# Attention stage of a graph-attention and expert-FFN kernel: order of the weight loads and roundings, and the gate's product on ScalarE

### What is the reference?

```python
# attention, on the normalised x
Wh = einsum('bnd,df->bnf', layernorm(x), W)
e = (Wh @ a1)[:, :, None] + (Wh @ a2)[:, None, :]
e = where(e > 0, e, 0.2 * e) + log(adj + 1e-6)
x = x + einsum('bij,bjf->bif', softmax(e), Wh)
# FFN, on the normalised x; the gate depends on the mean over graphs
n = layernorm(x)
w = softmax(mean(n, axis=0) @ Wr + br)
h = relu(bn1(einsum('bfd,edh->bfeh', n, W1) + b1))
h = relu(bn2(einsum('bfeh,ehk->bfek', h, W2) + b2))
y = einsum('bfeh,ehd->bfed', h, Wo) + bo
out = x + einsum('bfed,fe->bfd', y, w)
```

### What does the change do?

In the queue's step, the loads of W1 and W2 move from the end to the head. On ACT, W2's rounding (w_hi) moves from ahead of the exponential to behind the copy of the means. ACT takes over the product of the two high graphs for the gate, as two activations between s_sb and the exponential, one step later than GpSimd made it; GpSimd keeps the add, at the head of its step. GpSimd also does the work on the weights (sums, low parts) ahead of rstd_1 of the next group instead of behind it.

```diff
--- before.py
+++ after.py
@@ -339,6 +339,18 @@
 
                 def step(g, layer):
                     p = g[1]
+                    if layer == 1 and p == 0:
+                        e = g[0] - K0
+                        sp.wait_ge(wq_done, e + 1)
+                        w1_halves = w1[e].rearrange("(c p) (m n) -> c p m n", p=P, n=P)
+                        sp.dma_start(w_stage[:, 0:Q + 1:Q, :], w1_halves[0]).then_inc(w_loaded, 16)
+                        sp.dma_start(w_stage[:, 2:5:2, :], w1_halves[1]).then_inc(w_loaded, 16)
+                    if layer == 2:
+                        i = second(g)
+                        sp.wait_ge(wq_done, E + 1)
+                        sp.wait_ge(w_done, i + 1)
+                        sp.dma_start(w_half[p].rearrange("p (c n) -> p c n", c=C),
+                                     w2[i].rearrange("(c p) n -> p c n", p=P)).then_inc(w2_loaded[p], 16)
                     if exists(ago(g, -2)):
                         load_x(ago(g, -2))
                     b = ago(g, 3)
@@ -353,18 +365,6 @@
                     if exists(g):
                         wait(sp, p_done, num(g) - 1)
                         sp.dma_start(adj_sb[p][:, :, :], adj_g[num(g)]).then_inc(adj_loaded[p], 16)
-                    if layer == 1 and p == 0:
-                        e = g[0] - K0
-                        sp.wait_ge(wq_done, e + 1)
-                        w1_halves = w1[e].rearrange("(c p) (m n) -> c p m n", p=P, n=P)
-                        sp.dma_start(w_stage[:, 0:Q + 1:Q, :], w1_halves[0]).then_inc(w_loaded, 16)
-                        sp.dma_start(w_stage[:, 2:5:2, :], w1_halves[1]).then_inc(w_loaded, 16)
-                    if layer == 2:
-                        i = second(g)
-                        sp.wait_ge(wq_done, E + 1)
-                        sp.wait_ge(w_done, i + 1)
-                        sp.dma_start(w_half[p].rearrange("p (c n) -> p c n", c=C),
-                                     w2[i].rearrange("(c p) n -> p c n", p=P)).then_inc(w2_loaded[p], 16)
                     if is_step(g, 2 * K0 - 1):
                         sp.wait_ge(x1_stored[0], 16)
                         load_x1(sp, 0)
@@ -424,6 +424,12 @@
                 def step(g, layer):
                     if is_step(g, BN_STEP):
                         batch_norm_constants()
+                    h = ago(g, 4)
+                    if exists(h) and not is_step(h, G - 2) and not is_step(h, G - 1):
+                        pool.wait_ge(x1s_high_done, num(h) + 1)
+                        wait(pool, acc_high_done, num(h))
+                        nc.gpsimd.tensor_tensor(acc[:, HB:, :], acc[:, HB:, :], x1s_high[:, :, :],
+                                                ALU.add).then_inc(acc_high_done, 1)
                     t = ago(g, 3)
                     if exists(t) and not is_step(t, G - 1):
 
@@ -436,18 +442,6 @@
                         nc.gpsimd.tensor_tensor(rstd_all[:, num(t), :], ve2[:, :], minus_half[:, 0:GB],
                                                 ALU.pow).then_inc(rstd2_done, 1)
                         pool.wait_ge(rstd2_done, num(t) + 1)
-                    if exists(t) and not is_step(t, G - 2) and not is_step(t, G - 1):
-
-                        wait(pool, acc_high_done, num(t))
-                        nc.gpsimd.tensor_tensor(x1s_high[:, :, :], x1[p][:, HB:, :],
-                                                rstd_all[:, num(t), HB:, None].to_broadcast([P, HB, D]),
-                                                ALU.mult).then_inc(x1s_high_done, 1)
-                        pool.wait_ge(x1s_high_done, num(t) + 1)
-                        nc.gpsimd.tensor_tensor(acc[:, HB:, :], acc[:, HB:, :], x1s_high[:, :, :],
-                                                ALU.add).then_inc(acc_high_done, 1)
-                    nxt = ago(g, -1)
-                    if exists(nxt):
-                        rstd_1(nxt)
                     if layer == 1 and g[1] == 0:
                         e = g[0] - K0
                         ws = w_stage
@@ -473,6 +467,9 @@
                                                 w_half[g[1]],
                                                 w_hi[:, i, :, :].rearrange("p c n -> p (c n)").bitcast(F32),
                                                 ALU.subtract).then_inc(w_done, 1)
+                    nxt = ago(g, -1)
+                    if exists(nxt):
+                        rstd_1(nxt)
                     if is_step(g, G + 1):
                         tile_sums(pool, 0)
 
@@ -498,15 +495,18 @@
                             last = nc.scalar.activation(s_sb[:, b4, :], ps_s[:, b4, :], ACT.Identity,
                                                         bias=wh[a[1]][:, b4, D:D + 1])
                         last.then_inc(s_done, 1)
+                    h = ago(g, 4)
+                    if exists(h) and not is_step(h, G - 2) and not is_step(h, G - 1):
+                        act.wait_ge(rstd2_done, num(h) + 1)
+                        wait(act, acc_high_done, num(h))
+                        for b4 in range(HB, GB):
+                            last = nc.scalar.activation(x1s_high[:, b4 - HB, :], x1[h[1]][:, b4, :], ACT.Copy,
+                                                        scale=rstd_all[:, num(h), b4:b4 + 1])
+                        last.then_inc(x1s_high_done, 1)
                     if layer == 1 and p == 1:
                         e = g[0] - K0
                         act.wait_ge(wq_sum, 4 * (e + 1))
                         nc.scalar.activation(wq_hi[:, e, :, :], w_stage[:, 0:Q, :], ACT.Copy).then_inc(wq_hi_done, 1)
-                    if layer == 2:
-                        i = second(g)
-                        act.wait_ge(w2_loaded[p], 16 * (g[0] - K1 + 1))
-                        nc.scalar.activation(w_hi[:, i, :, :].rearrange("p c n -> p (c n)"),
-                                             w_half[p], ACT.Copy).then_inc(w_hi_done, 1)
                     if exists(a):
                         act.wait_ge(neg_m_done, num(a) + 1)
                         wait(act, p_done, num(a))
@@ -520,6 +520,11 @@
                         act.wait_ge(stats2_done, num(t) + 1)
                         nc.scalar.activation(mean_all[:, num(t), :], mv2[t[1]][:, :, 0],
                                              ACT.Copy).then_inc(mean2_done, 1)
+                    if layer == 2:
+                        i = second(g)
+                        act.wait_ge(w2_loaded[p], 16 * (g[0] - K1 + 1))
+                        nc.scalar.activation(w_hi[:, i, :, :].rearrange("p c n -> p (c n)"),
+                                             w_half[p], ACT.Copy).then_inc(w_hi_done, 1)
                     if exists(g):
                         act.wait_ge(wh_ready, num(g) + 1)
                         act.wait_ge(rstd1_done, num(g) + 1)
```

### Where does the old version spend its time?

One profiled execution on the slowest core, in us unless ns is written; L12 is line 12 of the kernel. 1 busy time (PEld: TensorE's weight loads), 2 busy tenths in 40 slices (PEclk: granted clock), 3 DMA queues, 4 the chain that ended last, 5 costly groups with the idle time before them and its releaser, 6 DMA issues.

```text
span 2493.9 us, 45085 instructions
## 1 busy us (share of the span) xinstructions
PE 2408.0 (97%) x16308; PEld 2220.2 (89%) x16308; DVE 1711.3 (69%) x2445; ACT 1591.3 (64%) x2465; POOL 462.3 (19%) x423
## 2 busy tenths in 40 slices
PE   8997769999999999999999999999999999999999
PEld 6776658999999999999999999999999999999998
DVE  5997676666666666666666666666666666666665
ACT  4665446666666666666666666666666666666665
POOL 4786442111111100110111111111111100110110
PEclk9999889999999999999999999999999999999999
DMA  5765520000000000000000000000000000000000
GB/s 160 230 226 175 179 89 26 27 25 25 25 25 25 25 25 25 25 17 25 17 17 25 25 25 25 25 25 25 25 25 25 25 25 25 25 17 19 15 18 26
DMA packets 91178, 116.16 MB, mean 47 GB/s; under 512 B 4700, under 2 KB 78856, under 8 KB 91144
## 3 DMA queue, kind: packets, MB, share of 16 engines
q1 hardware_dynamic: 91144, 115.73, 14.2%
HBM read 82.16 MB, written 33.55 MB: 46 GB/s over the span
## 4 chain that ended last, share of the span: by engine, by line
PE 85%; DVE 1%; ACT 0%; issue 0%; ACTq 0%; DVEq 0%
PE ps_y L1173 29%; PE ps_wide L171 29%; PE ps_wide L1155 26%; PE ps_t L132 1%; DVE h_lo L1060 0%; PE ps_y L1221 0%; DVE h L1067 0%; DVE z L1053 0%; DVE x1t L124 0%; ACT h_hi L962 0%; DVE feat_sum L1093 0%; ACT v L967 0%; DVE resb L179 0%; DVE z L1043 0%; DVE h_lo L1075 0%
## 5 line engine op out<-in xcount | busy, mean ns | idle before, releaser
L967 ACT ACTIVATE v<-ps_wide,bn_cols 128x256 f32<-128x256 f32 x768 | 434.3, 565 | 398.7 <-PE ps_wide L1155 271.5
L975 ACT ACTIVATE h<-ps_wide,bn_cols 128x512 f32<-128x512 f32 x512 | 399.1, 779 | 327.4 <-PE ps_wide L171 327.4
L1173 PE MATMUL ps_y<-wo_lo,h_hi 128*128 128x256 f32 x2048 | 578.8, 283 | 0.0
L1173 PE MATMUL ps_y<-wo_hi,h_hi 128*128 128x256 f32 x2048 | 577.1, 282 | 1.6 <-DVE h_lo L1075 1.6
L1173 PE MATMUL ps_y<-wo_hi,h_lo 128*128 128x256 f32 x2048 | 578.3, 282 | 0.0
L1155 PE MATMUL ps_wide<-xq_hi,wq_hi 128*128 128x256 f32 x1792 | 505.4, 282 | 16.6 <-PEq L185 11.0
L1155 PE MATMUL ps_wide<-xq_lo,wq_hi 128*128 128x256 f32 x1792 | 509.1, 284 | 0.0
L1155 PE MATMUL ps_wide<-xq_hi,wq_lo 128*128 128x256 f32 x1792 | 506.4, 283 | 0.0
L1075 DVE TENSOR_TENSOR h_lo<-h,h_hi 128x1024 fp32r<-128x1024 f32 x256 | 318.2, 1243 | 241.8 <-ACT h_hi L981 241.8
L1053 DVE SCALAR_TENSOR_TENSOR z<-ps_wide,bn_cols,v 128x512 f32<-128x512 f32 x256 | 192.3, 751 | 318.1 <-PE ps_wide L1155 318.1
L171 PE MATMUL ps_wide<-h_hi,w_hi 128*128 128x512 f32 x1024 | 404.2, 395 | 2.1 <-DVE h_lo L1060 2.1
(11 more groups left out here) (131 smaller groups left out, 3067.4 us busy)
## 6 DMA issues: line engine op xcount, KB each, us to landing
x_sb<-in_x SPq DMA_DIRECT2D x32, 512.0 KB, 3.9
res<-in_x SPq DMA_DIRECT2D x32, 512.0 KB, 5.7
x1t<-x_scratch SPq DMA_DIRECT2D x32, 512.0 KB, 3.3
resb<-x_scratch SPq DMA_DIRECT2D x32, 512.0 KB, 3.3
out<-resb SPq DMA_DIRECT2D x32, 512.0 KB, 3.0
adj_sb<-in_adj SPq DMA_DIRECT2D x32, 256.0 KB, 5.9
x_scratch<-h SPq DMA_DIRECT2D x16, 512.0 KB, 4.7
x_scratch<-w_bc SPq DMA_DIRECT2D x16, 512.0 KB, 4.5
```

The source lines that it names most:

```text
L967: nc.scalar.activation(v[:, slot, :], ps_l1[:, 0, 0:H], ACT.Identity, bias=bn_cols[:, 1, cols], scale=bn_cols[:, 0, cols]).then_inc(done, 1)
L975: nc.scalar.activation(h2[:, m, :], ps_l2[:, m, :], ACT.Relu, bias=bn_cols[:, 3, cols], scale=bn_cols[:, 2, cols]).then_inc(r2_done, 1)
L1173: mm = nc.tensor.matmul(ps_y[:, b4, :], h[:, c, cols], w[:, e, c, :], start=(e == 0 and k == 0 and b4 % per_bank == 0), stop=(e == E - 1 a ...
```

### What were the times without the change?

| | us |
|---|---|
| median of 3 runs | 2495.61 |
| lowest, highest | 2493.82, 2496.11 |
| the profiled execution: its time | 2495.65 |
| the profiled execution: its span | 2493.9 |
| PE busy | 2408.0 (97%) |
| DVE busy | 1711.3 (69%) |
| ACT busy | 1591.3 (64%) |
| POOL busy | 462.3 (19%) |

### Faster or slower?

New time over old: 0.9849, so faster.

| | before | after |
|---|---|---|
| median, us | 2495.07 (4 runs) | 2457.37 (4 runs, 2456.39 to 2458.35) |
| ratio after / before | | 0.9849, 95% interval 0.9832 to 0.9866 |
| span of the profiled execution, us | 2493.9 | 2455.4 |

The kernel is 37.7 us, 1.5%, faster. The two spans differ by 38.5 us, and the starts of l_sb on VectorE cut that into stretches. The seventh l_sb belongs to step 7, the first l_sb of layer 2 to step 22, and layer 2 ends with the l_sb of step 30. (VectorE forms l_sb, the scores after the leaky step, once in each step, so the distance from one l_sb to the next is the length of a step.)

What follows compares the result with a forecast made beforehand. The prediction took attention steps as a loop through the engines, VectorE nearly full at 7.94 us when nothing holds the exponential. Its terms, -37.6 - 12.8 + 2 = -48 us, gave 2448 us, range 2438 to 2464.

Steps and rivals of the forecast that it cites:

- layer 2, by far the largest term: The 8 layer-2 steps: earlier W2 load and later rounding cut each to about 8.2 us, saving 37.6 us.
- the term for layer 1: The 8 layer-1 steps with a held exponential: each falls from 9.79 to 8.15 us, saving 12.8 us.
- the small terms: Handover to the FFN: 2 us lost; steps before and after the two layers: change under 1 us.
- the strongest way to no gain: Queue: loads land late or W1's load holds the x load; each of 32 steps waits about 1.5 us longer: 2496 us.

### Why was the prediction right, and where its sizes were off?

The main cause of the gain is that W2's load no longer holds a step of layer 2 (the 8 steps that prepare the experts' second weights). Before, it was issued last in its queue step, ACT stood idle 5.85 to 7.48 us ahead of each of its 8 roundings, and the exponential, p_sb and TensorE's transposes waited behind ACT; the 8 steps took 103.14 us. With the load issued 11.2 us ahead of its use and the rounding behind the exponential they took 69.45 us: 33.7 of the 37.7 us.

The load was late in every step because it stood in a loop with the exponential that it held. In the timeline before, from one rounding of W2 (at 255.02) to the next:

```profile
255.56 1.26 ACT L515 ACTIVATE e_sb<-l_sb,neg_m 128x128 f32<-128x128 f32 x4
...
256.85 0.69 DVE L656 SCALAR_TENSOR_TENSOR p_sb<-adj_sb,e_sb 128x512 f32<-128x512 f32 x1 [4.17 <-ACT e_sb L515]
...
257.46 1.40 DVE L558 BATCH_NORM_STATS2 st<-x_sb 128x6 f32<-128x256 f32 x4
...
259.07 0.37 SPq L326 DMA_DIRECT2D x_sb<-in_x  x1
...
262.37 0.46 SPq L366 DMA_DIRECT2D w_stage<-in_L_ffn_W  x1
...
267.60 0.63 ACT L508 ACTIVATE w_hi<-w_stage 128x512 f32 x1 [5.85 <-DMA w_stage<-in_L_ffn_W]
```

The exponential follows the rounding, p_sb follows the exponential, and behind it on VectorE come the statistics of x. Only when they have read x may the queue start its next step with the load of the next x; over 212 to 312 us it waited 59.3 us for them. W2's load follows 3.30 us later, and ACT can round it 5.23 us after its issue: 0.54 + 1.29 + 0.61 + 1.61 + 3.30 + 5.23 = 12.58 us, near the mean step of 12.89. The change takes the load out of this loop (it no longer comes last in the queue's step) and the exponential too (it no longer stands behind the rounding).

The measured 2457.37 us lies 9 us above the forecast 2448 and inside its range of 2438 to 2464. The range held because layer 2, by far the largest term, came out near; the term for layer 1 failed by 9.2 us, and the small terms, which together came out about 3 us better than forecast, hid part of that.

**Layer 2: the mechanism was right, the size near.** The forecast was 37.6 us saved, with steps of 8.2 us; it was 33.7, with steps of 8.68, since the loop named under layer 1 bounds these steps as well. Both halves of the remedy were tried alone. Only issuing the loads first took 28.6 us off layer 2 (the kernel took 2475.57 us); only rounding later took 20.6 us off it (2473.58 us). They are two ways to the same end and do not add up: either the data is there when ACT comes to it, or less stands behind the wait. With the loads alone first, the steps after the first took 8.88 us, so what the later rounding adds to the earlier load is at most about 0.2 us a step; no run separates it there from GpSimd's new order. TensorE's granted clock, on average 0.87 of full speed over 212 to 312 us before, was 1.00 throughout layer 2 after. The waits had left TensorE idle for about 3.5 us a step (28.2 us in 8 waits for p_sb), and part of its work then ran at 1.2 GHz in place of 2.4: its transposes of p took 0.38 us each in place of 0.27. This was a result and not the cause: after the first of these steps VectorE had neg_m, the scores' maximum, ready 3.7 to 5.5 us before the exponential began.

**Layer 1: this term was mis-sized, 12.8 us forecast and 3.6 measured.** Layer 1 is the 16 steps that prepare the first weights; in every second one the exponential was held by the rounding of W1. The forecast read the spacing of VectorE's l_sb (one a step), 7.94 us in a free step and 9.79 in a held one, as the price of the two kinds of step, and expected the held one to fall to about 8.15 with the free one as it was. That was the step that failed. The pair took 17.73 us, and the two numbers only say how it is shared out on an engine that has slack: a late exponential pushes VectorE back in one step, and it catches up in the next. The pace was set elsewhere already. The loop of attention product and projection on TensorE and the copies wh, xnT and pT on ACT, which release the next attention product, took 9.02 us where the exponential was held and 8.70 where it was free. After, the two turns take 8.63 and 8.70 us, and l_sb are 8.48 and 8.85 apart. So lifting the hold could give only about 0.4 us a pair. Eight held steps make 3.2 us of it, close to the 3.6 measured. With half of the projection's products left out, which shortens the projection in this loop from 3.65 to 1.90 us, every step of both layers fell to 7.95 us and the kernel to 2437.39 us, with VectorE busy 40.00 of 40 us: 7.94 was the bound of VectorE, as the forecast said, but not the bound of the kernel. That edit lightens TensorE too, but TensorE alone was not the bound of the changed kernel: in each turn of the loop it waited about 0.4 us for wh and 0.32 us for pT, with VectorE and ACT idle in part as well.

**The gate's product: fits in ACT's idle time, and gives nothing.** The forecast put 0.78 us of activations and the rounding of W1 into a gap of 2.66 us ahead of the exponential. The activations took 0.96 us, the gap itself shrank to 2.04 us, and 0.23 us were left. With the product put back on GpSimd the kernel took 2458.29 us against 2457.37, and the two layers took the same to 0.1 us. VectorE's p_sb then took 1.23 us in place of 0.68, since GpSimd's multiply overlaps it, and VectorE was busy 39.6 of 40 us in place of 37.1, for the same step. The Trainium skill (SBUF — State Buffer, SBUF: two separate sides) says that of a VectorE instruction with both inputs in SBUF and a GpSimd instruction that reads SBUF, the one that starts first blocks the other until it is done; the trace agrees with it, with p_sb stretched by 0.55 us on average and, where looked at, ending 0.54 us after the multiply. The Trainium skill (Perfetto Trace Analysis, Identifying the Most-Contended Engine) advises to find the bottleneck by the highest occupancy, by which VectorE at 39.6 of 40 us would be it. Here the measurement differs: 2.5 us of that busy time were taken away without a change of the step. It was a near thing, though: with the product on GpSimd VectorE had 0.1 us left in a step.

**Handover: forecast 2 us lost, 1.1 measured.** The last l_sb to the FFN's first product took 18.45 us before and 19.50 after, and 18.46 with the product back on GpSimd. The cost is that of the last add, which GpSimd now makes ahead of rstd_2 and the tile sums (the sums of the FFN's first input): these start 9.63 us after the last l_sb, against 8.58 with the product on GpSimd.

**The start was not forecast.** The first l_sb comes 0.9 us earlier after. It lay between 26.13 and 27.25 us in all five kernels that do the whole computation, in no order that follows the edits. What moves it is the first projection on TensorE: its 16 products took 6.55 us before, 5.74 after and 6.01 to 6.70 in the other three, against 3.65 in the later steps, and from its end to the first l_sb it is 4.03 to 4.04 us in all five. Why it differs stays open. No edit touches it, and it varies by as much between kernels with the same start, so this 0.9 us of the gain is luck.

**What the forecast overlooked, and the change had covered.** The loads at the head of the queue's step can hurt. The forecast named this, W1's load holding the x load behind it, as the strongest way to no gain. With the loads first and nothing else, layer 1 was 9.95 us slower, since W1's load waits for GpSimd's wq_lo (the low part of the weights before, in the same buffer) and holds the transfers of x, x1 and res behind it; x1 waited 3.00 us for res. The change avoids this by running wq_lo ahead of rstd_1 on GpSimd: with the loads first and that order layer 1 took 129.73 us, without the order 143.28, with all else in layer 1 equal. The forecast gave this part of the diff no price; it is worth 13.5 us and belongs with the move of the loads.

### To carry to other kernels

Spacings between instructions of one engine price a step only if that engine has no slack; where long and short steps alternate, take the average of the pair, and follow the loop that closes from one step to the next, here attention product to attention product, adding its parts from start to start. A transfer moved to the head of an in-order queue brings its wait along: move what it waits for ahead as well. Where an engine waits for the same load in every step, look at what let the queue issue it: it may be the very work that the load holds. A busy share near 100% doesn't name the bottleneck; shortening another engine's work in the loop does.

### What did the runs show of the hardware?

GpSimd's instructions on SBUF stretch VectorE's two-input ones when they start ahead of them. p_sb took 1.23 us on average beside GpSimd's multiply and 0.68 without. In the kernel before with only the loads moved first, l_sb took up to 1.76 us in place of 0.68. In its timeline here w_lo on GpSimd starts 0.54 us ahead of l_sb and ends at 251.00, and l_sb ends 0.55 us after it:

```profile
249.55 1.45 POOL L472 TENSOR_TENSOR w_lo<-w_stage,w_hi 128x512 f32 x1
...
250.09 1.46 DVE L618 SCALAR_TENSOR_TENSOR l_sb<-s_sb 128x512 f32<-128x512 f32 x1 [0.22 <-ACT s_sb L498]
```
